# Routed experts' first layer computed transposed, with each block's weights fetched from a DRAM table

### Which function is being tuned?

```python
xn = layernorm(x)
# attention: q, k, v = xn @ W.T + b; softmax(q k / sqrt(8), causal) @ v; @ Wo.T + bo
probs = softmax(xn @ w_router)
top_vals, top_idx = top_k(probs, 2)
gates = top_vals / sum(top_vals)
h1 = einsum('td,edh->eth', xn, w1)          # 8 experts, 128 -> 256
h3 = einsum('td,edh->eth', xn, w3)
y = einsum('eth,ehd->etd', silu(h1) * h3, w2)
out = sum over the 2 chosen experts of gate * y
out = out + silu(xn @ sw1) * (xn @ sw3) @ sw2   # shared expert
x = x + attention(xn) + out
```

### What does the change do?

The weights of all 8 experts are copied at the start, by DMA, into a DRAM table `wall` of 8 x 128 rows with 768 numbers each (w1, w3 and both halves of w2). SyncE loads registers with the row of each block's expert and fetches a pair's weights into one of three SBUF slots. `block_up` takes the weights as the stationary operand and the tokens as the moving one, in fp32 instead of three fp32r products, so the hidden layer comes out transposed; `block_hidden`, `copy_hidden` and `tokens_lo` are gone. The factor 0.5 of the experts' w2 moves into the gates. The shared expert keeps its weights in SBUF.

```diff
+    wall = nc.dram_tensor("wall", [E * P, WROW], F32, kind="Internal")   # WROW = 2 * HID + NH * D, WSLOTS = 3
...
-        w13hi, w13lo = sb("w13hi", [P, NE, 2 * HID], F32R), sb("w13lo", [P, NE, 2 * HID], F32R)
-        w2s = sb("w2s", [P, NE, NH, D])
+        wblk = [sb(f"wblk{i}", [P, 2, WROW]) for i in range(WSLOTS)]
+        wshi, wslo = sb("wshi", [P, 2 * HID], F32R), sb("wslo", [P, 2 * HID], F32R)
+        w2s = sb("w2s", [P, NH, D])
...
+            def load_weights(n, q, rows):
+                k = NP * n + q
+                if k == 0:
+                    sp.wait_ge(d_wall, 16 * (2 + NH))
+                if k >= WSLOTS:
+                    sp.wait_ge(y_full, k - WSLOTS + 1)
+                for u in range(2):
+                    sp.dma_start(wblk[k % WSLOTS][:, u, :], wall[bass.ds(rows[2 * q + u], P), :])\
+                      .then_inc(w_in[k % WSLOTS], 16)
...
+            rows = wall[:].rearrange("(e p) c -> e p c", p=P)
+            sp.dma_start(rows[:, :, 0:HID], w1).then_inc(d_wall, 16)
+            sp.dma_start(rows[:, :, HID:2 * HID], w3).then_inc(d_wall, 16)
+            for a in range(NH):
+                sp.dma_start(rows[:, :, 2 * HID + a * D:2 * HID + (a + 1) * D], w2[:, a * P:(a + 1) * P, :])\
+                  .then_inc(d_wall, 16)
...
                 if 0 <= a < GROUPS:
+                    load_weights(a, 2, experts)
                     rows_of_max(a, 1)
                 if f >= 0:
                     load_residual(f)
+                if 0 <= a < GROUPS:
+                    load_weights(a, 3, experts)
...
+                if 0 <= a < GROUPS:
+                    load_weights(a, 4, experts)
                 if n < GROUPS:
                     rows_of_max(n, 0)
                     if n == 0:
                         stack(p, 0)
                     load_blocks(n, 0, PER - 2)
+                    experts = experts_of(n)
+                    load_weights(n, 0, experts)
                     if 0 < n and p < GROUPS:
                         stack(p, 0)
                     load_blocks(n, PER - 2, PER)
+                    load_weights(n, 1, experts)
...
-            def tokens_hi(k):
+            def copy_tokens(k):
...
-                nc.scalar.activation(xghi[:], tokens, ACT.Copy).then_inc(xg_hi, 1)
+                nc.scalar.activation(xgT[:], tokens, ACT.Copy).then_inc(xgT_copied, 1)
...
-            def copy_hidden(k):
-                act.wait_ge(hT_full, k + 1)
-                if k >= 1:
-                    act.wait_ge(y_full, k)
-                nc.scalar.activation(bhT[:], Bk[:, 0, :], ACT.Copy).then_inc(hT_copied, 1)
...
-                nc.vector.tensor_scalar(gden[:], expgap[:], 1.0, None, ALU.add).then_inc(gated, 1)
+                nc.vector.tensor_scalar(gden[:], expgap[:], 1.0, 2.0, ALU.add, ALU.mult).then_inc(gated, 1)
...
-            def tokens_lo(k):
-                dve.wait_ge(xg_hi, k + 1)
-                nc.vector.tensor_tensor(xglo[:], tokens, xghi[:].bitcast(F32), ALU.subtract).then_inc(xg_split, 1)
...
-            def block_up(n, q, of):
+            def block_up(n, q):
                 k = NP * n + q
-                pe.wait_ge(xg_split, k + 1)
...
+                pe.wait_ge(xgT_copied, k + 1)
+                pe.wait_ge(w_in[k % WSLOTS], 16 * 2 * (k // WSLOTS + 1))
+                if k > 0 and (n < LAST or q == 0):
                     pe.wait_ge(y_copied, k)
                 for u in range(2):
-                    hi, lo = xghi[:, u * P:(u + 1) * P], xglo[:, u * P:(u + 1) * P]
-                    whi = w13hi[:, bass.ds(of[2 * q + u], 1), :].rearrange("p o h -> p (o h)")
-                    wlo = w13lo[:, bass.ds(of[2 * q + u], 1), :].rearrange("p o h -> p (o h)")
-                    nc.tensor.matmul(Bk[:, u, :], hi, whi, start=True, stop=False)
-                    nc.tensor.matmul(Bk[:, u, :], hi, wlo, start=False, stop=False)
-                    last = nc.tensor.matmul(Bk[:, u, :], lo, whi, start=False, stop=True)
+                    for c in range(2 * NH):
+                        last = nc.tensor.matmul(Bk[:, u, c * P:(c + 1) * P], wblk[k % WSLOTS][:, u, c * P:(c + 1) * P], xgT[:, u * P:(u + 1) * P],
+                                                start=True, stop=True)
                 last.then_inc(up_full, 1)
-            def block_hidden(n, q):
-                k = NP * n + q
-                pe.wait_ge(bhid_done, k + 1)
-                for u in range(2):
-                    for hh in range(NH):
-                        last = nc.tensor.transpose(Bk[:, 0, (NH * u + hh) * P:(NH * u + hh + 1) * P],
-                                                   bhid[:, u, hh * P:(hh + 1) * P], ident[:])
-                last.then_inc(hT_full, 1)
...
                     for hh in range(NH):
-                        w = w2s[:, bass.ds(of[2 * q + u], 1), hh, :].rearrange("p o d -> p (o d)")
+                        w = wblk[k % WSLOTS][:, u, 2 * HID + hh * D:2 * HID + (hh + 1) * D]
                         last = nc.tensor.matmul(y_bank(n)[:, u * D:(u + 1) * D],
-                                                bhT[:, (NH * u + hh) * P:(NH * u + hh + 1) * P], w,
+                                                bhid[:, u, hh * P:(hh + 1) * P], w,
                                                 start=(hh == 0), stop=(hh == NH - 1))
-            def experts_of(n):      (TensorE's register loads; SyncE has its own now)
...
```

More of the change, by code:

```diff
@@ L63, in program @@
     NOWHERE = 1 << 20
+    WROW, WSLOTS = 2 * HID + NH * D, 3
     STRIDE = CAP + P
@@ L147, in program @@
         unfilled = sb("unfilled", [P, E], I32)
-        tab_e = [sb(f"tab_e{i}", [P, BATCH, LINE], I32) for i in range(2)]
+        tab_w = [sb(f"tab_w{i}", [P, BATCH, LINE], I32) for i in range(2)]
         tab_row = [sb(f"tab_row{i}", [P, BATCH, LINE], I32) for i in range(2)]
@@ L157, in program @@
         yidx = [sb(f"yidx{i}", [P, PER], U32) for i in range(2)]
-        xghi, xglo = sb("xghi", [P, 2 * P], F32R), sb("xglo", [P, 2 * P], F32R)
-        bhid, bhT = sb("bhid", [P, 2, HID]), sb("bhT", [P, 4 * P])
+        xgT, bhid = sb("xgT", [P, 2 * P]), sb("bhid", [P, 2, HID])
         ysb = [sb(f"ysb{i}", [P, 2, D]) for i in range(2)]
@@ L193, in yl_of @@
             return yl[:] if m <= GROUPS - BATCH else yl_last[m - (GROUPS - BATCH + 1)]
[L196 to L199, removed]
+        raw_shared = pt[:].rearrange("p s a c -> p (s a c)")[:, 0:2 * HID]
         Sc = ctx.enter_context(nc.psum_tensor("Sc", [P, 2, BANK], F32))
@@ L209, in program @@
         d_watt, d_w2, d_bias = sem("d_watt"), sem("d_w2"), sem("d_bias")
-        d_w13 = [sem(f"d_w13_{k}") for k in range(3)]
+        d_wall, d_wsh = sem("d_wall"), sem("d_wsh")
         c_ident, c_small, c_const = sem("c_ident"), sem("c_small"), sem("c_const")
@@ L216, in program @@
         wqk_hi, wqk_split = sem("wqk_hi"), sem("wqk_split")
-        wexp_hi, wexp_split, wsh_split, w2_half = sem("wexp_hi"), sem("wexp_split"), sem("wsh_split"), sem("w2_half")
+        wsh_hi, wsh_split, w2_half = sem("wsh_hi"), sem("wsh_split"), sem("w2_half")
         x_in = [sem(f"x_in{i}") for i in range(4)]
@@ L240, in program @@
         xg_in, meta = sem("xg_in"), sem("meta")
-        xgT_full, xg_hi, xg_split = sem("xgT_full"), sem("xg_hi"), sem("xg_split")
+        w_in = [sem(f"w_in{i}") for i in range(WSLOTS)]
+        xgT_full, xgT_copied = sem("xgT_full"), sem("xgT_copied")
         up_full, tanh_done, silu_done, bhid_done = sem("up_full"), sem("tanh_done"), sem("silu_done"), sem("bhid_done")
-        hT_full, hT_copied, y_full, y_copied = sem("hT_full"), sem("hT_copied"), sem("y_full"), sem("y_copied")
+        y_full, y_copied = sem("y_full"), sem("y_copied")
         y_sent = [sem(f"y_sent{i}") for i in range(2)]
@@ L352, in load_residual @@
             def load_residual(g):
-                if g == 0:
-                    sp.wait_ge(wsh_split, 1)
                 if g >= RING:
@@ L408, in load_blocks, with experts_of @@
                     sp.dma_start(xgb[:, j, :], byexp[b][bass.ds(row, P), :]).then_inc(xg_in, 16)
+            def experts_of(n):
+                b, i = divmod(n, BATCH)
+                sp.wait_ge(tabled, TABLE * (b + 1))
+                _, rows = nc.values_load_multi_w_load_instructions(
+                    tab_w[b % 2][0:1, i, 0:PER], engines=[SP_ENGINE], min_val=0, max_val=(E - 1) * P,
+                    skip_runtime_bounds_check_because="P times a count of E - 1 comparisons")
+                return rows
+            def load_weights(n, q, rows):
[7 more added lines that the diff above has]
+                      .then_inc(w_in[k % WSLOTS], 16)
             def load_results(m):
@@ L435, in _ @@
             sp.dma_start(bo_b[:], bo.partition_broadcast(P)).then_inc(d_bias, 16)
+            for at, sw in ((0, sw1), (HID, sw3)):
+                sp.dma_start(raw_shared[:, at:at + HID], sw).then_inc(d_wsh, 16)
             load_x(2)
             load_x(3)
[L438 to L444, removed]
             load_x(4)
@@ L447, in _ @@
```

(97 more changed lines are left out.)

### What does the profiler show before the change?

One profiled execution on the slowest core, in us unless ns is written; L12 is line 12 of the kernel. 1 busy time (PEld: TensorE's weight loads), 2 busy tenths in 40 slices (PEclk: granted clock), 3 DMA queues, 4 the chain that ended last, 5 costly groups with the idle time before them and its releaser, 6 DMA issues.

```text
span 932.0 us, 22403 instructions
## 1 busy us (share of the span) xinstructions
PE 825.3 (89%) x7800; PEld 632.3 (68%) x7800; DVE 675.1 (72%) x1980; ACT 484.4 (52%) x842; POOL 512.6 (55%) x628
## 2 busy tenths in 40 slices
PE   4788889989899999989889999999989998999883
PEld 4657666767667676767667676767667676767562
DVE  6878767777787777867798786778776676766434
ACT  4423555555555554555555554555645555555550
POOL 3771746565574747556474755647465454444451
PEclk9996999999999999999999999999999999999996
DMA  7434240514333241523425151333415142331105
GB/s 206 131 90 97 65 108 31 131 36 102 87 79 80 66 125 59 132 72 93 117 60 125 47 143 54 93 105 79 118 48 130 37 111 62 92 83 47 59 26 147
DMA packets 103821, 83.30 MB, mean 89 GB/s; under 512 B 13919, under 2 KB 86757, under 8 KB 103712
## 3 DMA queue, kind: packets, MB, share of 16 engines
q1 hardware_dynamic: 94496, 64.92, 27.9%
q0 software_dynamic: 9216, 16.94, 5.7%
HBM read 31.30 MB, written 25.33 MB: 61 GB/s over the span
## 4 chain that ended last, share of the span: by engine, by line
PE 44%; DVE 32%; issue 10%; POOL 5%; ACT 5%; DMA 2%; SPq 0%; DVEq 0%; POOLq 0%; ACTq 0%
PE A L1278 6%; PE Bk L1424 6%; PE Sc L1285 5%; DVE mx L978 5%; DVE bhid L1014 4%; DVE bhid L1011 4%; PE Y L1315 3%; PE Bk L1408 3%; DVE mx L977 3%; PE M L1362 3%; PE M L1224 2%; PE Bk L1398 2%; PE Bk L1400 2%; ACT xghi L684 2%; PE Bk L1399 2%
## 5 line engine op out<-in xcount | busy, mean ns | idle before, releaser
L525 POOL TENSOR_SCALAR_AFFINE_SELECT pt<-pt 128x512 f32<-128x512 f32 x256 | 166.0, 649 | 312.3 <-ACT pt L665 311.9
L665 ACT ACTIVATE pt<-A 128x768 f32<-128x768 f32 x256 | 208.0, 812 | 91.2 <-PE A L1278 87.0
L509 POOL DMA_INDIRECT ychoice<-ysb,yidx x160 | 159.0, 994 | 40.0 <-issue 40.0
L977 DVE TENSOR_REDUCE mx<-Sc 128x2 f32<-128x256 f32 x248 | 104.2, 420 | 89.0 <-PE Sc L1285 88.5
L978 DVE TENSOR_REDUCE mx<-Sc 128x2 f32<-128x512 f32 x248 | 168.6, 680 | 0.0
L1278 PE MATMUL A<-qst,kst 32*128 32x256 f32 x1024 | 129.4, 329 | 19.9 <-DVE mx L978 14.8
L1278 PEld LDWEIGHTS A<-qst,kst 32*128 32x128 f32 x1024 | 78.4, 184 | 74.0 <-issue 58.7
L1285 PE MATMUL Sc<-later,ident_r 128*128 128x256 f32 x496 | 128.1, 341 | 0.0
L1271 PE MATMUL Sc<-kst,qst 32*128 32x256 f32 x992 | 127.5, 335 | 0.0
L499 POOL DMA_INDIRECT byexp<-xn,slot_u x112 | 110.9, 990 | 28.4 <-issue 26.6
L1285 PEld LDWEIGHTS Sc<-later,ident_r 128*128 128x128 f32 x496 | 76.0, 193 | 34.5 <-issue 2.5
(11 more groups left out here) (220 smaller groups left out, 1618.9 us busy)
## 6 DMA issues: line engine op xcount, KB each, us to landing
xgb<-byexp SPq DMA_DIRECT2D x160, 65.0 KB
qst<-qkhi SPq DMA_DIRECT2D x64, 128.0 KB
kst<-qkhi SPq DMA_DIRECT2D x64, 128.0 KB
yl<-ychoice SPq DMA_DIRECT2D x26, 256.0 KB, 3.4
qst<-qklo SPq DMA_DIRECT2D x32, 128.0 KB
kst<-qklo SPq DMA_DIRECT2D x32, 128.0 KB
res<-in_L_attn_x SPq DMA_DIRECT2D x16, 256.0 KB
out<-res SPq DMA_DIRECT2D x16, 256.0 KB, 2.4
```

The lines of the kernel that those rows point to most:

```text
L509: nc.gpsimd.indirect_dma_start(out=ychoice[:], in_=ysb[k % 2][:, u, :], in_offset=None, out_offset=bass.IndirectOffsetOnAxis(ap=yidx[n % 2 ...
L525: nc.gpsimd.affine_select(out=diag, in_=diag, compare_op=ALU.is_ge, fill=0.0, base=0, pattern=[[0, 2], [0, 2], [1, P]], channel_multiplier ...
L665: nc.scalar.activation(pt[:, p % SLOTS], A[:, :, 0:3 * P], ACT.Exp, scale=SCALE).then_inc(exp_done, 1)
L977: nc.vector.reduce_max(own[:, QT * s, j0:j0 + 2], sc[:, :, 0:P], AX.X).then_inc(max_done, 1)
```

### How fast was the old version?

| what | value |
|---|---|
| median of 3 runs | 930.97 us |
| the profiled execution's own time, its span | 933.96 us, 932.0 us |
| TensorE matmuls busy (PE) | 89% |
| TensorE weight loads busy (PEld) | 68% |
| VectorE busy (DVE) | 72% |
| ScalarE busy (ACT) | 52% |
| GpSimd busy (POOL) | 55% |
| DMA, all queues | 83.30 MB, mean 89 GB/s |
| chain that ended last | PE 44%, DVE 32%, issue 10%, POOL 5%, ACT 5%, DMA 2% |

### What happened to the run time?

The edit saved 1.2% of the run time.

The changed kernel takes 921.28 us (median of 4 runs, 920.19 to 923.64) against 932.99 us for the kernel before (median of 4 runs beside it): the ratio is 0.9878, 95% interval 0.9848 to 0.9908, 11.7 us less. The forecast was 906 us, a gain of 25 us.

What follows compares the result with a forecast made beforehand. TensorE was taken to bound the kernel, busy 825.3 of 932.0 us. Gains of 4 (TensorE work), 11 (registers) and 10 (handover) summed to 25 us: 906 us predicted, between 884 and 928.

Steps and rivals of the forecast that it cites:

- TensorE's work hardly moves: In each pair of blocks, a longer first layer against four transposes removed: 0.05 us saved, 4 us over 80 pairs.
- TensorE's register loads at the head of a group: Ten registers loaded before the value matmuls move to SyncE: some 0.7 us in 16 groups, 11 us gained.
- the handover of the tokens: VectorE's subtraction and ScalarE's hidden copy vanish: 0.5 us in 48 pairs, 24 us, about 10 after the maxima refill.
- the doubled traffic: Weight fetches add 62.9 MB to the SyncE queue's 64.92 MB, 27 points of share; no wait expected.
- The strongest way to a slower kernel: Weights delay stacked queries and keys past group starts, 2 us in 16 groups without gain: 955 us; chance of slower 0.11.
- the 107 us of gaps: TensorE's idle time in the kernel before, claimed to be mostly short waits on VectorE and ScalarE around the experts' blocks.
- the eight fp32 matmuls of 128 columns: New first layer of a pair, claimed to take 1.78 us against 1.38 us for the old six matmuls of 512 columns.

### Why was the prediction half right?

The cause of the measured outcome: the change takes away an old handover of each pair that was worth 32.2 us and pays 20.7 us for a longer first layer. The 32.2 us were measured by putting the pieces back into the changed kernel one after another: the transposes of the hidden layer 11.9 us, the copy of their result on ScalarE 0.0, the subtraction on VectorE behind both 13.4, TensorE's registers 6.9. With all of them back the kernel took 953.44 us, 20.7 us more than the kernel before in the same set of runs. The 20.7 us, put down to the longer first layer, are what was left over, so 32.2 - 20.7 = 11.5 us must come out near the measured gain of 11.7 and does not confirm the split. What a piece costs depends on the order: the subtraction put back first cost 0.4 us, and at the price of work that was added to the first layer of the changed kernel the longer first layer would cost about 34 us and not 20.7. With all the pieces back TensorE was busy 31.5 us more than in the kernel before in a span only 19.8 us longer, so part of the longer first layer may fill waits there; how much is open.

- That TensorE's work hardly moves, a longer first layer (+0.40 us a pair) for four transposes fewer (-0.45), and that this leaves 4 us: this step failed. The amounts were right, 1.80 us against six matmuls of 0.23, and TensorE's busy time fell by only 6 us. But the two were offset as if a microsecond of TensorE cost the same anywhere. The transposes stood behind the products, while TensorE had to wait for VectorE's maxima in any case; without them that wait grew from 14.8 to 37.9 us. Put back, 36 us of transposes cost 11.9 us. As much work put into the first layer, which tanh, products and maxima wait for in a row, cost 37.7 us. With the remainder of 20.7 us as the price of the longer first layer, the step is worth 11.9 - 20.7 = -8.8 us instead of +4, which is 12.8 of the 13.5 us by which the forecast gain of 25 was too large; at 34 us it would be worth -22. That wait for the maxima was counted in the prediction, but as a discount on the handover, from 24 to 10 us, and not on the transposes.
- That TensorE's register loads at the head of a group give 11 us: the sign was right, the size was measured at 6.9 us, with registers that stood in for the old ones. The wait that was priced, for issue ahead of the value matmuls' weights, stood 83 times in the kernel before, 25.8 us in all, and 31 times in the changed kernel, 5.3 us, so it was not one wait at the head of each of 16 groups. With the stand-in registers it was 7.9 us, so what made the rest of it is not shown.
- That the handover of the tokens gives 24 us less what the maxima refill, entered as 10 in the sum: with the subtraction put back over transposes and copy it measured 13.4 us. That this is near 10 is in part luck, since the prediction gave the credit to the 0.42 us of the subtraction itself and to the copy. The subtraction put back alone cost 0.4 us, the copy over the transposes 0.0. It is the wait for ScalarE ahead of the subtraction, 75.3 us with transposes and copy in front and 30.6 without, that made VectorE late; TensorE's waits for VectorE that came with it are 7.7 of the 13.4 us. And it is more the transposes than the copy that delay the tokens: they account for 0.44 of the 0.71 us by which the tokens' copy starts later after the products.
- That the doubled traffic costs nothing: right. With weights fetched for three pairs only the kernel took 921.57 us against 921.28. The strongest way to a slower kernel, weights that hold up the stacked queries and keys, did not come about. Its 955 us did not follow from its own terms either: 2 us in 16 groups on top of 931 are 963.
- That most of the 107 us of gaps are short waits around the experts' blocks was read too widely: in the kernel before, 39 us of TensorE's gaps lie in the first 40 us and after 865 us, and its waits for the products and the maxima came to 18.4 and 14.8 us.

That the eight fp32 matmuls of 128 columns are no cheaper than six fp32r matmuls of 512 was read from a row of the shared expert's second layer, 1.78 us, and 16 instructions in 1.80 us bore it out: 0.225 us for one fp32 matmul of 128 columns, 0.23 us for one fp32r matmul of 512. The Trainium skill, "FP8 and Floating Point Precision", section "TensorE Precision Notes", says that true fp32 takes four passes through the PE array; the trace agrees with a factor of four a column, though it shows two instructions for a matmul and not the passes.

### What carries over to other kernels?

Do not net work that is added on an engine against work that is removed from it elsewhere in its program: price each where it stands, by asking what the engine would do in its place. Work that stands while the engine's next step waits for another engine is free as far as that wait reaches (23 of the 36 us of transposes here), and taking it away buys a wait; work that a chain of other engines waits for is paid in full (37.7 us for 35.6). And where an instruction was taken from an engine that works in program order, look at the idle time ahead of it, not at its length: VectorE's 34 us of subtraction cost 0.4 us with 31 us of idle time ahead of it and 13.4 us with 75 us. The Trainium skill, "Perfetto Trace Analysis", section "Optimization Strategies", advises, when the matmul engine idles waiting for other engines, to optimize those that block the critical path. The trace agrees with the limit to that path: for the subtraction put back alone TensorE's matmuls waited once, 1.2 us, and its 34 us on VectorE cost 0.4 us.

### What did the runs show of the hardware that was not expected?

The SyncE queue took 62.9 MB more without a measurable cost: 48.1% of the DMA engines' time in place of 27.9%. TensorE's matmuls have no wait for weights that is listed in the profile and one for a DMA of the tokens, 1.1 us, beside the 5.2 us for the router's weights at the start that the kernel before has too. Its share grew by 20 points where the old queue's rate would have given 27; the weights' rows of 3,072 bytes moved faster per byte than the queue's mean packet before (64.92 MB in 94,496 packets, 687 bytes).

The granted clock of TensorE differed at the start: from 40 to 95 us it was 0.57 on the mean in the profile after and 0.84 before (its two levels are 1.2 and 2.4 GHz), and from 19 to 40 us 0.50 and 1.00. In the 19 us ahead of that it was 1.00 in both, with TensorE busy for 7.80 and 8.41 us, so its load there was much the same. The run with the transposes put back has the start of the changed kernel and was granted 1.00 throughout the first 95 us, so the start does not decide it. The lower clock shows no cost there: the second group's first exponentials on ScalarE began at 132.6 us there, at 131.9 us in the changed kernel and at 130.0 us before. From these to the last group's first exponentials the changed kernel took 723.9 us and the kernel before 735.9, so the gain was made in the middle. The executions of the changed kernel had mean clocks of 0.944 to 0.977 in 920.19 to 923.64 us, the slowest of them with the highest clock, so the time did not follow it.
